# Cross-attention and expert layer on one core: attention outputs divided in the projection's layout by transfers, and the output projection placed in free score buffers

**Trace summary.** One profiled execution on the slowest core, in us unless ns is written; L12 is line 12 of the kernel. 1 busy time (PEld: TensorE's weight loads), 2 busy tenths in 40 slices (PEclk: granted clock), 3 DMA queues, 4 the chain that ended last, 5 costly groups with the idle time before them and its releaser, 6 DMA issues.

```text
span 436.7 us, 11158 instructions
## 1 busy us (share of the span) xinstructions
PE 367.2 (84%) x4287; PEld 236.7 (54%) x4288; DVE 219.6 (50%) x836; ACT 257.0 (59%) x362; POOL 101.6 (23%) x168
## 2 busy tenths in 40 slices
PE   3989998899999999999999789861119899999893
PEld 2556555345354535453545368760009788888793
DVE  5568983845363535353535498858888001011110
ACT  2248466799999999999999433340000353534430
POOL 4144689400000000000000000000000435555553
PEclk9999999899999999999999999965557999999998
DMA  8324985405450615063740003330000213131210
GB/s 273 100 73 139 271 266 157 143 4 151 153 158 5 193 62 159 15 206 112 225 152 4 0 1 135 140 113 0 1 0 2 71 48 101 51 100 51 90 46 27
DMA packets 30784, 43.60 MB, mean 100 GB/s; under 512 B 5456, under 2 KB 18694, under 8 KB 30729
## 3 DMA queue, kind: packets, MB, share of 16 engines
q1 hardware_dynamic: 27832, 36.24, 26.7%
q0 software_dynamic: 2560, 6.30, 4.8%
q10 hardware_dynamic: 337, 0.32, 0.2%
HBM read 30.76 MB, written 13.58 MB: 102 GB/s over the span
## 4 chain that ended last, share of the span: by engine, by line
PE 62%; DVE 19%; ACT 12%; issue 4%; DMA 2%; POOL 0%; POOLq 0%; ACTq 0%; DVEq 0%
PE ps L883 15%; PE ps L863 14%; ACT pbuf L714 9%; PE ps L1039 8%; PE ps L1049 8%; PE ps L848 5%; DVE v_st L1377 3%; PE ps L832 3%; PE ps L965 2%; DVE pbuf L1120 2%; DVE pbuf L1291 2%; DMA pbuf<-in_ctx 1%; PE ps L981 1%; ACT mid L759 1%; DMA mid<-token_rows,take_ix 1%
## 5 line engine op out<-in xcount | busy, mean ns | idle before, releaser
L714 ACT ACTIVATE pbuf<-ps 128x1024 f32<-128x1024 f32 (+3 forms) x192 | 169.1, 1032 | 4.1 <-PE ps L863 4.0
L1291 DVE SCALAR_TENSOR_TENSOR pbuf<-pbuf,seen 128x128 f32<-128x128 f32 (+2 forms) x288 | 72.7, 291 | 71.6 <-ACT pbuf L714 71.6
L863 PE MATMUL ps<-q_st,k_st 98*32 98x512 bf16 (+4 forms) x2048 | 102.1, 319 | 2.6 <-ACT pbuf L714 2.6
L883 PE MATMUL ps<-pbuf,v_st 128*32 128x512 f32 (+4 forms) x1024 | 98.2, 478 | 2.9 <-DVE pbuf L1291 2.8
L863 PEld LDWEIGHTS ps<-q_st,k_st 98*32 98x32 bf16 x2048 | 52.3, 96 | 69.3 <-issue 27.0
L1478 DVE SCALAR_TENSOR_TENSOR mid<-ps,slot_gate,mid 128x256 f32<-128x256 f32 x20 | 9.7, 484 | 81.2 <-PE ps L1049 81.2
L749 ACT COPY piece_f<-wts 128x1024 f32 x20 | 20.9, 1045 | 48.7 <-DVE more L1465 45.1
L1049 PE MATMUL ps<-wts,mid 128*128 x160 | 39.0, 387 | 4.7 <-ACT mid L759 3.9
L883 PEld LDWEIGHTS ps<-pbuf,v_st 128*32 128x32 f32 x1024 | 27.7, 110 | 27.9 <-issue 11.5
L1039 PE MATMUL ps<-mid,piece_f 128*128 128x128 f32 x320 | 39.1, 275 | 1.2 <-ACT mid L754 0.7
L1039 PEld LDWEIGHTS ps<-mid,piece_f 128*128 128x128 f32 x320 | 38.7, 192 | 2.6 <-ACT mid L754 1.0
(11 more groups left out here) (199 smaller groups left out, 419.5 us busy)
## 6 DMA issues: line engine op xcount, KB each, us to landing
wts<-in_L_ffn_W SPq DMA_DIRECT2D x16, 512.0 KB, 5.2
k_st<-k_cut SPq DMA_DIRECT2D x48, 147.2 KB, 3.0
q_st<-q_cut SPq DMA_DIRECT2D x48, 128.0 KB, 2.9
token_rows<-pbuf SPq DMA_DIRECT2D x4, 1024.0 KB, 4.3
q_cut<-wts SPq DMA_DIRECT2D x8, 384.0 KB, 3.1
k_cut<-wts SPq DMA_DIRECT2D x8, 384.0 KB, 3.6
xres<-in_x SPq DMA_DIRECT2D x4, 512.0 KB, 6.8
pbuf<-in_L_xattn_Wkv SPq DMA_DIRECT2D x1, 512.0 KB, 7.0
```

The lines of the kernel that those rows point to most:

```text
L714: nc.scalar.activation(pbuf[:, s % 2, r, c0:c1], st_ps[(s * GH + r) % NST][:, c0:c1], ACT.Exp, scale=SCALE).then_inc(exp_done, 1)
L863: last = nc.tensor.matmul(st_ps[(s * GH + r) % NST][c:c + 32, a:z], k_st[pa][:, r, t * P + c:t * P + c + 32], q_st[pa][:, r, q0 + a - c0:q ...
L883: last = nc.tensor.matmul(o_ps[32 * r:32 * r + 32, a:z], v_st[pa][:, t, r, :], pbuf[:, s % 2, r, a + dc:z + dc], start=(t == 0), stop=(t = ...
L1291: last = nc.vector.scalar_tensor_tensor(a, a, 3.0e38, seen[:, off:off + w], ALU.min, ALU.mult)
```

**Starting point.**

| before | |
|---|---|
| time, median of 3 runs | 439.74 us (439.19 to 440.65) |
| profiled execution | 438.48 us, span 436.7 us |
| busy, share of the span | PE 367.2 us (84%), DVE 219.6 (50%), ACT 257.0 (59%), POOL 101.6 (23%) |
| chain that ended last | PE 62%, DVE 19%, ACT 12%, issue 4%, DMA 2% |
| exponentials, line L714 | ACT, 192 of them, 169.1 us busy, 4.1 us idle before them |
| granted PE clock, mean | 0.943 of full speed |

**Computes.**

```python
# x (2,1024,256), ctx (2,154,256), 16 heads of 16, 8 experts, F = 512, all float32
def xattn(x, mem):                       # x is layernorm(x)
    q = x @ Wq
    k, v = split(concat(mem, x) @ Wkv)
    dots = heads(q) @ heads(k).T * 16 ** -0.5
    attn = softmax(where(j > i + 154, -inf, dots))
    return merge_heads(attn @ heads(v)) @ Wout + bout
def ffn(xt):                             # xt is layernorm(x), (2048,256)
    probs = softmax(xt @ Wg)             # (2048,8)
    sel = top 256 tokens of each expert; tok2exp = best selecting expert, else argmax
    return sum_e (tok2exp == e) * weight * (gelu(xt @ W1[e]) @ W2[e])
x = x + xattn(layernorm(x), ctx)
x = x + ffn(layernorm(x))
```

**Change tried.**

- After each of the first 7 groups, the copy goes to `raw`. SP sends its sums to memory and back spread over 128 partitions, DVE takes their reciprocals four steps into the next group, SP sends these out and back, each repeated over 16 partitions, and moves the 4 heads' outputs to `pk`, where they lie as the projection wants them. GpSimd multiplies. The loads of the next queries and keys are issued in two halves around these transfers.
- The last group is still turned, divided on DVE and turned back, in two halves.
- The projection is done for two tiles at a time, in one bank: two pairs of batch 0 ahead of the last value products, two behind them, then batch 1.
- The second normalisation of 12 tiles moves from DVE to ACT (scale and shift), 4 stay on DVE; the sum with the residual is written in place, and the rows are stored from two places in 8 transfers. The turned rows are copied, and the logits made, for two tiles at a time.
- The keys' pieces are 154, 512 and 512 columns (context first) instead of 512, 512 and 154, and the first pieces are projected before the tokens are turned.

The core of the diff; the functions that do the old tile-by-tile work are removed (two of the lines stand for them).

```diff
-        oT = mid[:, :].rearrange("p (b g n) -> p b g n", b=NB, g=NG)
+        pk = mid[:, 0:NB * KT * S].rearrange("p (b k n) -> p b k n", b=NB, k=KT)
+        raw = mid[:, NB * KT * S:NB * KT * S + S]
+        den = mid[:, NB * KT * S + S:NB * KT * S + 2 * S]
+        xn2a = mid[:, NB * KT * S + 2 * S:NB * KT * S + 2 * S + QT * D].rearrange("p (t n) -> p t n", t=QT)
...
-            k = [[("k", b, m, n0, min(512, J - n0)) for n0 in range(0, J, 512)] for m in range(KT)]
+            k = [[("k", b, m, a, z - a) for (a, z) in ((0, M), (M, M + 512), (M + 512, J))] for m in range(KT)]
...
-                return ([("c", b)] + flip[0] + [q[0][0], v[0], k[0][0], v[1]] + flip[1]
...
+                return ([("c", b), k[0][0]] + flip[0] + [q[0][0], v[0], k[0][1], v[1]] + flip[1]
+                        + [q[0][1], k[0][2], q[1][0], k[1][0], v[2], k[1][1], v[3], q[1][1], v[4], k[1][2]])
+            return ([("c", b), k[0][0], k[1][0]] + flip[0] + [q[0][0], k[0][1]] + flip[1]
...
+        WTILES = [0, 2, 4, 6, 12, 14, 8, 10]
+        WBANK = [0, 1, 2, 3, 5, 2, 4, 3]
...
+            def sums_away(g):
+                sp.wait_ge(raw_done, g + 1)
+                sp.dma_start(sums_d[g], raw[HD:P:VC, :]).then_inc(sums_out, 16)
+            def pack(g):
+                b, k, pa = g // NG, g % NG // 2, g % 2
+                for r in range(GH):
+                    at = GH * HD * pa + HD * r
+                    sp.dma_start(pk[at:at + HD, b, k, :], raw[VC * r:VC * r + HD, :]).then_inc(packed, 16)
+            def sums_back(g):
+                sp.wait_ge(sums_out, 16 * (g + 1))
+                sp.dma_start(sums_t[:, :], sums_d[g].rearrange("r (a n) -> (r a) n", n=GH * S // P)).then_inc(sums_in, 16)
+            def spread(g):
+                pa = g % 2
+                sp.wait_ge(recs_done, g + 1)
+                sp.dma_start(recs_d[g].rearrange("r (a n) -> (r a) n", n=GH * S // P), recs_t[:, :]).then_inc(recs_out, 16)
...
+                    sp.dma_start(den[at:at + HD, :], recs_d[g, r, :].partition_broadcast(HD)).then_inc(den_in, 16)
...
+            for g in range(2 * NG - 1):
+                shift_rows((g + 1) % 2, g + 1)
+                sp.wait_ge(pv_done, (g + 1) * NSTEP + 2)
+                sums_away(g)
+                if g + 2 < 2 * NG:
+                    stage(g % 2, (g + 2) // NG, (g + 2) % NG // 2, range(0, NPROD // 2))
+                sums_back(g)
+                pack(g)
+                if g + 2 < 2 * NG:
+                    stage(g % 2, (g + 2) // NG, (g + 2) % NG // 2, range(NPROD // 2, NPROD))
+                spread(g)
...
+            def scale(g):
+                b, k, at = g // NG, g % NG // 2, GH * HD * (g % 2)
+                pool.wait_ge(v_in, min(g + 3, 2 * NG))
+                pool.wait_ge(packed, 16 * GH * (g + 1))
+                pool.wait_ge(den_in, 16 * GH * (g + 1))
+                nc.gpsimd.tensor_tensor(pk[at:at + GH * HD, b, k, :], pk[at:at + GH * HD, b, k, :], den[at:at + GH * HD, :],
+                                        ALU.mult).then_inc(scaled, 1)
+                pool.wait_ge(scaled, g + 1)
...
+            def take_raw(n, half):
...
+                nc.scalar.copy(raw[:, 512 * half:512 * half + 512], o_ps[:, 512 * half:512 * half + 512]).then_inc(last_raw, 1)
+            def take_back(n, half):
+                act.wait_ge(back_ready, n + 1)
+                nc.scalar.copy(pk[GH * HD:P, 1, 1, 512 * half:512 * half + 512],
+                               bank(BACK[half])[GH * HD:P, :]).then_inc(back_done, 1)
...
+            def normal(t):
+                nc.scalar.activation((xn2a if t < QT else xn2b)[:, t % QT, :], xres[:, t, :], ACT.Identity,
+                                     bias=shift2[:, t:t + 1], scale=rstd[:, t:t + 1]).then_inc(xn2s_done, 1)
+            def take_xt2(n):
+                act.wait_ge(xt2_ready, n + 1)
+                if n >= NXT:
+                    act.wait_ge(lg_ready, 2 * (n - NXT + 1))
+                nc.scalar.copy(xt2_sb[:, n % NXT, :], bank(FLIPPED[n])).then_inc(xt2_done, 1)
...
+            take_raw(0, 1)
+            take_raw(1, 0)
+            take_back(0, 1)
+            take_back(1, 0)
...
+            def wout(n):
+                t, b = WTILES[n], WTILES[n] // QT
+                for i in range(2):
+                    at = (t % QT + i) * P
+                    for k in range(KT):
+                        last = nc.tensor.matmul(bank(WBANK[n])[:, i * D:(i + 1) * D], pk[:, b, k, at:at + P], wout_sb[:, k, :],
+                                                start=(k == 0), stop=(k == KT - 1))
+                last.then_inc(wo_ready, 1)
+            pe.wait_ge(exp_done, 2 * NG * NSTEP * GH + NST - 2)
+            pe.wait_ge(scaled, NG)
+            pe.wait_ge(w2_small, 32)
+            wout(0)
+            wout(1)
             for half in range(2):
                 values(1, NSTEP - 1, 2 * NG - 1, half)
...
-            def rows_out(t):
...
-            def back(t):
...
+            def flip(n, half):
+                pe.wait_ge(last_raw, n + 1)
+                for i in range(4):
+                    at = (4 * half + i) * P
+                    last = nc.tensor.transpose(bank(4 + half)[:, i * P:(i + 1) * P], raw[:, at:at + P], ident[:, :])
+                last.then_inc(flip_ready, 1)
+            def back(n, half):
+                pe.wait_ge(on_done, n + 1)
+                for i in range(4):
+                    last = nc.tensor.transpose(bank(BACK[half])[:, i * P:(i + 1) * P], on_sb[:, half, i * HC:(i + 2) * HC], ident[:, :])
+                last.then_inc(back_ready, 1)
+            pe.wait_ge(exp_done, 2 * NG * NSTEP * GH + NST - 1)
+            wout(2)
+            wout(3)
+            pe.wait_ge(exp_done, 2 * NG * NSTEP * GH + NST)
+            flip(0, 1)
+            flip(1, 0)
+            back(0, 1)
+            pe.wait_ge(x1_done, 2)
+            back(1, 0)
+            pe.wait_ge(scaled, 2 * NG - 1)
+            pe.wait_ge(back_done, 1)
+            wout(4)
+            pe.wait_ge(x1_done, 3)
+            wout(5)
+            pe.wait_ge(back_done, 2)
+            wout(6)
+            pe.wait_ge(x1_done, 4)
+            wout(7)
...
+            order = [(0, 1), (2, 3), (4, 5), (6, 7), (12, 13), (14, 15), (8, 9), (10, 11)]
...
+                xt2(n, tiles)
+                if n >= 1:
+                    logits(n - 1, order[n - 1])
+            logits(7, order[7])
...
+            def reciprocals(g):
+                v.wait_ge(sums_in, 16 * (g + 1))
+                if g:
+                    v.wait_ge(recs_out, 16 * g)
+                nc.vector.reciprocal(recs_t[:, :], sums_t[:, :]).then_inc(recs_done, 1)
             def masks(g0):
                 for s in range(1, NSTEP):
                     if g0 == 0 and s == NSTEP - 2:
                         digit_constants()
+                    if g0 > 0 and s == NSTEP - 2:
+                        reciprocals(g0 - 1)
...
+            def take_outputs(g0):
                 v.wait_ge(biased, TT)
                 v.wait_ge(pv_done, g0 * NSTEP + NSTEP + 2)
-                nc.vector.tensor_copy(
-                    oT[:, bass.ds(g0 // (2 * KT), 1), bass.ds(g0 % (2 * KT), 1), :].rearrange("p b g n -> p (b g n)"),
-                    o_ps).then_inc(o_free, 1)
+                if g0:
+                    v.wait_ge(sums_out, 16 * g0)
+                    v.wait_ge(packed, 16 * GH * g0)
+                nc.vector.tensor_copy(raw, o_ps).then_inc(raw_done, 1)
...
-            def normalise_heads(t):
...
+            def x1_pair(n):
+                t = WTILES[n]
+                v.wait_ge(wo_ready, n + 1)
+                x2 = xres[:, t:t + 2, :].rearrange("p t n -> p (t n)")
+                nc.vector.tensor_tensor(x2, x2, bank(WBANK[n]), ALU.add).then_inc(x1_done, 1)
...
+            def divide(n, half):
+                v.wait_ge(flip_ready, n + 1)
+                src = bank(4 + half).rearrange("p (g c) -> p g c", c=VC)
+                seq(nc.vector.reciprocal(rec[:, half, :], src[:, :, HD]))
+                nc.vector.tensor_tensor(on_sb[:, half, HC:].rearrange("p (g d) -> p g d", d=HD), src[:, :, 0:HD],
+                                        rec[:, half, :, None].broadcast_to([P, 4 * GH, HD]), ALU.mult).then_inc(on_done, 1)
...
+            x1_pair(0)
+            x1_pair(1)
+            seq(nc.vector.memset(on_sb[:, :, 0:HC], 0.0))
+            stats2(0)
+            divide(0, 1)
+            divide(1, 0)
+            x1_pair(2)
+            x1_pair(3)
+            stats2(1)
+            stats2(2)
+            stats2(3)
+            means2(0, QT)
+            x1_pair(4)
+            x1_pair(5)
+            refine2(0, 0, QT, True)
+            stats2(4)
+            stats2(5)
+            means2(12, 4)
+            x1_pair(6)
+            x1_pair(7)
+            refine2(1, 12, 4, True)
+            stats2(6)
+            stats2(7)
+            means2(8, 4)
+            refine2(2, 8, 4, False)
```

(188 more changed lines are left out.)

68 lines of the change are left out of this document (33 added, 35 removed).

**Outcome.** Run time went down by 2.8%.

The changed kernel took 427.24 us (median of 4 runs, 426.04 to 429.47) against 439.47 us before: ratio 0.9724, 95% interval 0.9675 to 0.9774, 12.2 us less. Run once more on another occasion it took 428.47 us against 440.21 us, ratio 0.9754 (0.9703 to 0.9805), 11.7 us less.

What follows compares the result with a forecast made beforehand. PE and DVE together were taken to bound the kernel behind the last group. Gains of 10.9 + 3 + 4 less 4, about 14 us off 439.7, gave 425.5 us, range 420 to 433.

Steps and rivals of the forecast that it cites:

- The count of turns: On PE behind the last group: 32 of the 96 recorded instructions remain (16 turns), saving some 10.9 us.
- the case for slower: Sums return late, DVE waits before masks, 7 groups lose over 2 us each, clock falls earlier: about 443 us, chance 0.06.
- The chain of the last group: Behind the last group: copy, turns, division, then last four tiles' statistics, root and refinement can't overlap, costing about 4 us.
- fewer handovers per tile: In the stage behind the last group: a gain of 4 us in the net sum.
- ScalarE's room: Behind the last group: 12 of 16 normalisations, 4.1 of 5.5 us, go from DVE to ACT, which has room.
- The division under the groups: The division's transfers and GpSimd's products run under the exponentials, which bound the groups; 0.5 us added for a late mask.
- The early context piece of the keys: The early key pieces give a gain of 0.5 us at most.
- The projections in free buffers: Of 14 us of projections for 16 tiles, 3.5 us move ahead of the last value products, half into a wait.
- the 3 us in its sum: A gain of 3 us in the net sum for the stage behind the last group, given without its make-up.

**Why the prediction was right, and where a term was off.**

- **The time and the direction.** Forecast were 14 us off 439.7, 425.5 us; measured were 12.2 us less and, on a second occasion, 11.7. The main cause is the one forecast, shorter work of two engines behind the last group of attention heads: from the start of the last exponential to the last logits, called the stage here, the traces show 49.5 us before and 38.8 us after, 10.7 us less in both traces of the changed kernel. With turns of 128x128 put back on TensorE, as many as the change saves (80), the stage took 47.0 us; with the 14 saved divisions put back on VectorE, 46.8 us; the whole kernel took 8.6 and 9.7 us longer. So neither engine had slack, and work put back on either alone takes back three quarters of the gain. The two costs, 8.2 and 8.0 us, add up to more than 10.7 us, so they are not shares of it; some 2.3 us of the second come from a clock that was at 0.50 for all of the turned rows and logits. Both were not put back together, and the work in pairs of tiles was not undone, so what that gave is not shown.
- **The count of turns.** The prediction took two recorded instructions for one turn, so that 32 of 96 would stay. The trace after has 8 + 8: one instruction is one turn, 80 are gone. The put-back turns cost 8.2 us, about 0.10 us each, where the prediction had taken 0.17 us for each record (16.3 us for 96) and came to 10.9 us. Too few turns and too high a rate work against each other: that the term is off by only 2.7 us is partly luck.
- **The term that was missed: the clock at the end of the stage.** The sum had no term for a granted clock that falls earlier; that stood only in the case for slower, with gaps on TensorE as its reason. In the changed kernel the clock fell from 1.00 to 0.50 at 267.1 us, behind 4.5 us in which TensorE only turned rows and made logits, and the rest of the stage was then bound by TensorE: logits of two tiles took 1.51 us, the turns 0.95. With 24 products whose results nobody reads (128x512, bfloat16) put among them, the clock stayed at 1.00, these took 0.79 and 0.49 us, and the stage was 34.7 us, with 5.2 us of the added products in it. So the low clock cost at least the 4.1 us by which the stage became shorter, and the whole was 4.2 us shorter too (424.22 against 428.47 us). Before, the clock fell as well, at 287.7 us, but 4.8 us ahead of the last logits; after, 15 us ahead. An estimate from these rates: behind the fall stand the logits of six pairs and the turns of four, which the low clock made 6 x 0.72 + 4 x 0.46 = 6.2 us longer; before, it cost at most half of 4.8 us. The difference, near 4 us, is about as large as the miss in the stage, 14 less 10.7. The Trainium skill, "TensorE: Matmul & The Clock Gate", Part 1 (the HAM clock gate), tells of two states, half and full, and of a default that is throttled until activity releases it; the trace agrees with the two levels, 1.00 and 0.50 of full speed, 2.4 and 1.2 GHz.
- **The chain of the last group.** The prediction took off 4 us for work that can't overlap: copy, turns and division of the last group, then statistics, root and normalisation of the last four tiles. The first part shows as VectorE's idle time of 4.2 us ahead of its first division; TensorE, busy with early projections, lost only 0.5 us from 252 to 256 us. The second part was not on the path: the last four tiles were normalised at 271.4 us, and TensorE, at the low clock, turned the first two of them at 275.5 us. The 4 us forecast as a gain from fewer handovers per tile were not tested by themselves.
- **ScalarE's room.** That ScalarE has room for 12 normalisations was right on average and wrong in place: it was busy without a pause from 261.2 to 268.8 us with normalisations of 0.5 us and copies, and TensorE waited 1.77 us for the copy of the third pair's turned rows. How much the order of these copies costs was not tried by itself. The wait stands in brackets:

```profile
268.89 1.88 PE L1091 MATMUL ps<-wg_sb,piece_f 128*128 128x8 f32 x8 [1.77 <-ACT piece_f L829]
```

- **The division under the groups.** Forecast 0.5 us of cost for a late mask; from the first to the last exponential the kernel took 171.2 us before and 170.7 and 171.5 us after, so no cost shows. The transfers, and GpSimd's products of 2.4 us each, ran under the exponentials, but for the last product. It held up the last mask by 2.1 us in one trace of the changed kernel; the projections placed ahead of the last value products filled that wait, and the stage took 38.8 us with it and without it.
- **The early context piece of the keys.** Forecast a gain of 0.5 us at most. With the old pieces and order the kernel took 430.37 us against 428.47, intervals that overlap, and the first exponential began at 70.6 us against 72.8 and 70.5 us in the two traces of the changed kernel. Neither gain nor loss is shown.
- **The projections in free buffers.** With the four pairs of batch 0's projections moved behind the last group's turns, the stage took 1.4 us more. The prediction's 3.5 us that move, half of them into a wait, are of that size; the 3 us in its sum, whose make-up it doesn't tell, are twice as much.
- **Open.** Behind the last logits the changed kernel took 145.3 and 144.7 us against 144.2, and kernels with the same program there up to 147.8. The traces with more time there are those in which the granted clock fell to 0.50 once more behind the choice of tokens (for 7 us in the two with 147.8); what made it fall in one execution and not in another no run told.

**What to carry to other kernels.**

When two engines are both nearly full in a stage, take work from both: work put back on either alone cost three quarters of the gain here. If the shortened stage ends in small products on TensorE, read the granted clock of that stretch: here it fell 15 us ahead of the stage's end instead of 5, and products that nobody reads paid for themselves (with 5.2 us of them added, the stage was 4.1 us shorter). Before a difference of 2 us at the start of a kernel, or of 3 us in a part that was not changed, is explained, look at a second trace of the same program and at its clock.

**What the runs showed of the hardware beyond that.**

A mask on VectorE (a product of 128x128 whose two inputs both lie in SBUF, the memory of the kernel's tiles) that ran beside GpSimd's product of 64x1024 took 2.35 us instead of 0.29. Timeline of the changed kernel, GpSimd, then VectorE:

```profile
244.43 2.34 POOL L667 TENSOR_TENSOR mid<-mid 64x1024 f32<-64x1024 f32 x1 [14.81 <-DMA mid<-reciprocals]
```

```profile
243.74 0.29 DVE L1454 SCALAR_TENSOR_TENSOR pbuf<-pbuf,seen 128x128 f32<-128x128 f32 x1 [0.54 <-ACT pbuf L790]
244.57 2.35 DVE L1454 SCALAR_TENSOR_TENSOR pbuf<-pbuf,seen 128x128 f32<-128x128 f32 x1 [0.54 <-ACT pbuf L790]
```

The mask began while GpSimd's product ran and ended just after it. In the second trace of the same kernel the mask came first, at 243.08 us, and took 0.29 us; the product began at 243.60. Both traces have a stage of 38.8 us, since the early projections covered it. VectorE's copy of a group's outputs, whose one input lies in PSUM, the banks into which TensorE writes, overlapped five of GpSimd's seven products in the first trace and took 1.23 us each time, as it did the two times it ran without one. The Trainium skill, "GPSIMD Engine Reference", section 1 (Specifications), says that GpSimd's SBUF interfaces are shared with VectorE, with contention for VectorE instructions that have two SBUF inputs; the mask is one of these and the copy is not, and the trace agrees on both. All 128x128 masks together took 67.4 us against 61.2 us before, with no cost to the groups.
